# Layer 1's scores from stacked high queries: one pass of 308 columns and two of 154

## The diff under test

In layer 1 the high query of a pair is written twice. Then two transfers on chip cross the halves: stack e holds head e's high query on both halves of the partitions. The second part of the keys' tile no longer holds the low keys block-diagonally; it holds for each head the high keys on one half of the partitions and the low keys on the other, 128 rows by 154 columns. The scores are the low query (both heads) against the block-diagonal high keys, 308 columns, and then for each head its stack of 128 rows against its stacked keys, 154 columns. The high-high and high-low products of one head are so summed in one pass. Layer 1's buffers of probabilities go from 4 to 3, the places of its items are set anew, and the stage before it makes a second copy of the high keys.

```diff
@@ -82,7 +82,7 @@
 
 UNITS = TILES
 GROUP = KC
-PROBS, NORMED, QUERIES, CATS, RINGS, RESTS = 4, 3, 3, 6, (4, 6), 2
+PROB_SETS, NORMED, QUERIES, CATS, RINGS, RESTS = (4, 3), 3, 3, 6, (4, 6), 2
 DRAINED = dict(Q="Q_drained", XT="x_split", YT="y_split", SS="SS_drained", U="U_drained", PV="O_split", PR="rest_split")
 GENERIC = 3
 
@@ -96,17 +96,17 @@
 
 
 UNIT = (dict(S=-3.3, M=-3.1, E=-2.2, NR=-2.2, NP=-2.1, PT=-0.2, PH=0.4, PL=0.5),
-        dict(S=-3.3, M=-2.7, E=-2.1, NR=-1.5, NP=-3.1, PT=-0.1))
+        dict(S=-3.6, M=-2.6, E=-2.1, NR=-1.3, NP=-2.5, PT=-0.2))
 PAIR = (dict(Q=-6.8, QE=-6, QL=-6, PV=2.4, OH=2.9, OL=3.3),
-        dict(Q=-6.7, QE=-5.9, QL=-5.7, PH=1.7, PL=2.0))
+        dict(Q=-8.5, QE=-7.3, QL=-6.8, QC=-6.5, PH=1.5, PL=2.4))
 DUO = (dict(),
-       dict(PR=2.7, RH=3.4, RL=3.7, PV=(4.4, 5.1), OH=(5.3, 5.8), OL=(5.9, 6.2)))
+       dict(PR=2.5, RH=3.1, RL=4.3, PV=(4.6, 5.2), OH=(5.4, 5.8), OL=(6.3, 6.3)))
 QUAD = (dict(WO=3, each=0.9, RD=6.3),
-        dict(WO=3.3, each=1.0, RD=6.5))
+        dict(WO=2.9, each=0.1, RD=6.2))
 TILE = (dict(XT=(-8.5, -7.9), XH=(-8, -7.7), XL=(-7.9, -7.8), LD=(-16.7, -15.5), LN=(-14.2, -11.5), LP=(-11.5, -10.5), LR=(2.7, 4.3), BI=(6.7, 9.6)),
-        dict(XT=(-9.1, -7.7), XH=(-8.6, -7.5), XL=(-8.1, -7.1), LD=(-15.8, -14.4), SS=(-14.1, -10.9), SD=(-13.0, -10.1), BI=(-4.9, -3.2)))
+        dict(XT=(-10.7, -9.1), XH=(-9.9, -9), XL=(-9.6, -8.6), LD=(-18.1, -14.5), SS=(-16.2, -13), SD=(-14.3, -12.3), BI=(-3, -2.3)))
 DONE = (dict(RN=0.1, RP=0.55, RQ=1.25, RS=2.95, YT=2.3, YH=2.8, YL=3, ST=3, U=4.7, UE=5.6),
-        dict(RN=1.0, RP=0.35, RQ=2.05, RS=2.35, RT=2.85, ST=3.5))
+        dict(RN=0.9, RP=-0.35, RQ=1.05, RS=2.75, RT=2.95, ST=6))
 
 
 def places(layer):
@@ -274,6 +274,11 @@
 def keys_low(nc, x, bias, dst, high):
 
     return nc.vector.scalar_tensor_tensor(out=dst, in0=x, scalar=bias, in1=high.bitcast(F32), op0=ALU.add, op1=ALU.subtract)
+
+
+def stacked_keys(l, u, e, part, batch):
+
+    return l["kbd"][HD * part:HD * part + HD, batch, u, 1, KEYS * e:KEYS * e + KEYS]
 
 
 def by_batch(x):
@@ -765,7 +770,7 @@
     def _(pool):
         zero = Chain(pool, zeroed)
         for e in range(2):
-            off = l1["kbd"][HD * e:HD * e + HD, 0, :, :, KEYS * (1 - e):KEYS * (1 - e) + KEYS]
+            off = l1["kbd"][HD * e:HD * e + HD, 0, :, 0, KEYS * (1 - e):KEYS * (1 - e) + KEYS]
             zero.then(nc.gpsimd.memset(off.bitcast(F32), 0.0))
         nc.gpsimd.memset(ones[:], 1.0).then_inc(consts, 1)
         pool.wait_ge(consts, 1)
@@ -882,7 +887,8 @@
             x = job_bank(n)
             for e in range(2):
                 rows = slice(HD * e, HD * e + HD)
-                keys_low(nc, x[rows, 0:KEYS], bk[rows, i:i + 1], head_keys(l1, i, e, 1, 0), head_keys(l1, i, e, 0, 0))
+                keys_low(nc, x[rows, 0:KEYS], bk[rows, i:i + 1], stacked_keys(l1, i, e, 1, 0), head_keys(l1, i, e, 0, 0))
+                nc.vector.tensor_copy(stacked_keys(l1, i, e, 0, 0), head_keys(l1, i, e, 0, 0).bitcast(F32))
             keys_low(nc, x[:, SECOND:SECOND + KEYS].rearrange("p (a x) -> p a x", a=2), bk[:, i:i + 1],
                      late[:, i, 1].bitcast(F32R), late[:, i, 0].bitcast(F32R)).then_inc(keys_kept, 1)
 
@@ -962,13 +968,17 @@
         fresh = ring
     xt = [sb(name(f"xT_{x}"), [P, KC, BLOCK], F32R) for x in ("high", "low")]
     cat = [sb(name(f"catT_{x}"), [P, CATS, BLOCK], F32R) for x in ("high", "low")]
-    quads = layer == 1
+    quads, PROBS = layer == 1, PROB_SETS[layer]
     chunks = 2 if quads else 3
     pt = [sb(name(f"probsT_{x}"), [P, 2, chunks, BLOCK], F32R) for x in ("high", "low")]
     if quads:
         rest = [sb(name(f"rest_probsT_{x}"), [P, RESTS, 2, BLOCK], F32R) for x in ("high", "low")]
         rest_normed = sb(name("rest_normed"), [P, RESTS, TILES, P], F32)
-    qt = [sb(name(f"qT_{x}"), [P, QUERIES, BLOCK], F32R) for x in ("high", "low")]
+    if layer == 1:
+        qs = sb(name("qT_stacks"), [P, QUERIES, 3, BLOCK], F32R)
+        q_crossed = [sem(name(f"q_crossed{i}")) for i in range(QUERIES)]
+    else:
+        qt = [sb(name(f"qT_{x}"), [P, QUERIES, BLOCK], F32R) for x in ("high", "low")]
     probs = sb(name("probs"), [P, PROBS, PW], F32)
     normed = sb(name("normed"), [P, NORMED, chunks * P], F32)
     least = sb(name("least"), [P, 4, 2], F32)
@@ -1029,12 +1039,19 @@
                         sp.dma_start(cx[GAP * b:GAP * b + REM, 2, :], early["ctx"][b, MAIN:KEYS, :]).then_inc(keep["cx_in"], 16)
                     sp.dma_start(keep["bk"][:], early["bk"].rearrange("(c p) -> p c", p=P),
                                  allow_slow_non_contiguous=True).then_inc(keep["cx_in"], 16)
+            elif it.kind == "QC":
+                sp.wait_ge(s["Q_drained"], n + 1)
+                for e in range(2):
+                    rows, others = (slice(HD * x, HD * x + HD) for x in (e, 1 - e))
+                    sp.dma_start(qs[others, n % QUERIES, e, :].bitcast(F32), qs[rows, n % QUERIES, e, :].bitcast(F32)).then_inc(
+                        q_crossed[n % QUERIES], 16)
             elif it.kind == "KL":
                 u = n % per_block
                 sp.wait_ge(s["scores_ready"], UNITS * (n - per_block + 1))
                 for e in range(2):
-                    sp.dma_start(head_keys(l, u, e, slice(0, 2), 0).bitcast(F32),
-                                 l["kbd_dram"][HD * e:HD * e + HD, u].rearrange("p s a x -> p s (a x)")).then_inc(keys_in[u], 16)
+                    for part, copy in ((0, head_keys(l, u, e, 0, 0)), (0, stacked_keys(l, u, e, 0, 0)), (1, stacked_keys(l, u, e, 1, 0))):
+                        sp.dma_start(copy.bitcast(F32), l["kbd_dram"][HD * e:HD * e + HD, u, part].rearrange("p a x -> p (a x)")).then_inc(
+                            keys_in[u], 16)
             elif it.kind == "LR":
                 after(sp, s["out_ready"], it.nth - ring_tiles + 1)
                 after(sp, s["out_normed"], it.nth - ring_tiles + 1)
@@ -1084,14 +1101,26 @@
                 last.then_inc(s["Q_filled"], 1)
             elif it.kind == "S":
                 if j == 0:
-                    pe.wait_ge(s["Q_drained"], n + 1)
+                    if layer == 1:
+                        pe.wait_ge(q_crossed[n % QUERIES], 16 * 2 * (n // QUERIES + 1))
+                    else:
+                        pe.wait_ge(s["Q_drained"], n + 1)
                 after(pe, s["exp_done"], it.nth - 1)
                 resident = batch_of(block_of(n)) if layer == 0 else 0
                 if layer and j == 0 and block_of(n) == BLK_PER_BATCH:
-                    pe.wait_ge(keys_in[n % per_block], 16 * 2)
-                product(nc, S[it.nth % 2][:, 0:PAIRW], [q[:, n % QUERIES, P * j:P * j + P] for q in qt],
-                        [l["kbd"][:, resident, n % per_block, part, :] for part in range(2)], start=True, stop=True).then_inc(
-                    s["scores_ready"], 1)
+                    pe.wait_ge(keys_in[n % per_block], 16 * 6)
+                if layer == 1:
+                    q, bank_S = qs[:, n % QUERIES, :, P * j:P * j + P], S[it.nth % 2]
+                    high, stack = (l["kbd"][:, resident, n % per_block, part, :] for part in range(2))
+                    nc.tensor.matmul(bank_S[:, 0:PAIRW], q[:, 2, :], high, start=True, stop=False)
+                    for e in range(2):
+                        cols = slice(KEYS * e, KEYS * e + KEYS)
+                        last = nc.tensor.matmul(bank_S[:, cols], q[:, e, :], stack[:, cols], start=False, stop=(e == 1))
+                    last.then_inc(s["scores_ready"], 1)
+                else:
+                    product(nc, S[it.nth % 2][:, 0:PAIRW], [q[:, n % QUERIES, P * j:P * j + P] for q in qt],
+                            [l["kbd"][:, resident, n % per_block, part, :] for part in range(2)], start=True, stop=True).then_inc(
+                        s["scores_ready"], 1)
             elif it.kind == "PT":
                 side = it.nth % NORMED
                 pe.wait_ge(s["probs_normed"], it.nth + 1)
@@ -1163,8 +1192,12 @@
                 u = n % per_block
                 act.wait_ge(s["Q_filled"], n + 1)
                 after(act, s["scores_ready"], TILES * (n - QUERIES + 1))
-                nc.scalar.activation(qt[0][:, n % QUERIES, :], bank_of["Q", n, 0][:, 0:BLOCK], ACT.Identity,
-                                     bias=l["nbq"][:, u:u + 1]).then_inc(s["q_high"], 1)
+                if layer == 1:
+                    x = bank_of["Q", n, 0][:, 0:BLOCK].unsqueeze(1).to_broadcast([P, 2, BLOCK])
+                    nc.scalar.activation(qs[:, n % QUERIES, 0:2, :], x, ACT.Identity, bias=l["nbq"][:, u:u + 1]).then_inc(s["q_high"], 1)
+                else:
+                    nc.scalar.activation(qt[0][:, n % QUERIES, :], bank_of["Q", n, 0][:, 0:BLOCK], ACT.Identity,
+                                         bias=l["nbq"][:, u:u + 1]).then_inc(s["q_high"], 1)
             elif it.kind == "PH" and not quads:
                 act.wait_ge(s["pt_filled"], it.nth + 1)
```

(11 more changed lines are left out.)

## What the kernel has to compute

```python
q = (Q @ Wq + bq).reshape(b, lq, H, D_K)      # H = 16, D_K = 64
k = (K @ Wk + bk).reshape(b, lk, H, D_K)      # lk = 154
v = (V @ Wv + bv).reshape(b, lk, H, D_V)
scores = jnp.einsum('bqhd,bkhd->bhqk', q, k) / jnp.sqrt(jnp.float32(D_K))
scores = jnp.where(mask[:, None, None, :] == 0, -jnp.inf, scores)
alpha = jax.nn.softmax(scores, axis=-1)
out = jnp.einsum('bhqk,bkhd->bqhd', alpha, v).reshape(b, lq, H * D_V)
out = out @ Wo + bo + Q
return _layernorm(out, gamma, beta)
```

## Baseline

| | before |
|---|---|
| device time, median of 3 runs | 1261.22 us (1258.85 to 1261.35) |
| the profiled execution: time, span | 1261.65 us, 1259.8 us |
| TensorE busy, share of the span | 1205.4 us, 96% |
| VectorE | 872.4 us, 69% |
| ScalarE | 781.7 us, 62% |
| GpSimd | 736.8 us, 58% |
| mean granted TensorE clock | 0.98 |

### Profiler output for the unedited kernel

How to read it: one execution, slowest core, us unless ns; L and a number is a source line. 1 busy time by engine, 2 the same in 40 slices (tenths; PEclk the granted TensorE clock), 3 DMA queues, 4 the chain that set the end, 5 groups by cost and what they waited for, 6 DMA issues and landing times.

```text
span 1259.8 us, 27334 instructions
## 1 busy us (share of the span) xinstructions
PE 1205.4 (96%) x8195; PEld 1089.7 (86%) x8195; DVE 872.4 (69%) x2869; ACT 781.7 (62%) x2645; POOL 736.8 (58%) x1437
## 2 busy tenths in 40 slices
PE   3989999999999969899999999999999999999995
PEld 3689999999999957479999999999999999999994
DVE  4768777777777733867776776777677667767764
ACT  1356666666666615257666766776677677667772
POOL 5257887887887752033645654664565466456555
PEclk8989999999999988999999999999999999999999
DMA  7034122122221113520001100101110000011000
GB/s 232 34 118 155 52 68 77 60 68 68 68 63 57 51 50 99 106 68 1 9 27 35 35 10 26 36 9 52 50 35 10 27 34 16 21 35 35 10 10 34
DMA packets 44846, 64.56 MB, mean 51 GB/s; under 512 B 14773, under 2 KB 17077, under 8 KB 44701
## 3 DMA queue, kind: packets, MB, share of 16 engines
q1 hardware_dynamic: 41580, 62.56, 16.2%
q10 hardware_dynamic: 3121, 0.25, 0.2%
HBM read 44.76 MB, written 18.04 MB: 50 GB/s over the span
## 4 chain that ended last, share of the span: by engine, by line
PE 55%; POOL 1%; ACT 1%; DVE 0%; issue 0%; POOLq 0%; DVEq 0%
PE bank L194 15%; PE bank L195 15%; PE bank L196 15%; PE bank L1104 4%; PE bank L1068 2%; PE bank L1125 1%; PE bank L1126 1%; PE bank L1061 1%; PE bank L1111 1%; ACT rest_probsT_high_l L1182 0%; POOL ring_l L1365 0%; ACT probs_l L1201 0%; DVE rest_probsT_low_l L1251 0%; POOL ring_l L1355 0%; DVE ring_l L1291 0%
## 5 line engine op out<-in xcount | busy, mean ns | idle before, releaser
L1335 POOL TENSOR_TENSOR normed_l<-probs_l,inv_l 128x256 f32<-128x256 f32 x384 | 236.3, 615 | 357.4 <-DVE inv_l L1271 357.4
L1201 ACT ACTIVATE probs_l<-bank,least_l 128x154 f32<-128x154 f32 x768 | 292.6, 391 | 113.0 <-DVE least_l L1264 107.4
L1264 DVE CUSTOM_DVE_ANT_0 bank<-bank,mask 128x154 f32<-128x154 f32 x512 | 152.6, 340 | 143.1 <-PE bank L196 142.0
L194 PE MATMUL bank<-xT_high_l,wq_high 128*128 128x256 f32 x768 | 228.8, 298 | 3.7 <-DVE xT_low_l L1237 3.7
L196 PE MATMUL bank<-xT_high_l,wq_low 128*128 128x256 f32 x768 | 217.2, 283 | 0.0
L195 PE MATMUL bank<-xT_low_l,wq_high 128*128 128x256 f32 x768 | 217.2, 283 | 0.0
L194 PE MATMUL bank<-wo_high,catT_high_l 128*128 128x512 f32 x384 | 174.7, 455 | 3.8 <-DVE ring_l L1291 3.8
L1104 PE MATMUL bank<-ident,normed_l 128*128 128x128 f32 x896 | 160.0, 272 | 0.0
L1201 ACT ACTIVATION_READ_ACCUMULATOR probs_l<-bank,least_l 128x1 f32 x768 | 158.2, 206 | 0.0
L194 PEld LDWEIGHTS bank<-xT_high_l,wq_high 128*128 128x128 f32 x768 | 146.3, 191 | 10.0 <-issue 6.0
L195 PE MATMUL bank<-wo_low,catT_high_l 128*128 128x512 f32 x384 | 151.7, 395 | 0.0
(11 more groups left out here) (210 smaller groups left out, 3211.3 us busy)
## 6 DMA issues: line engine op xcount, KB each, us to landing
fresh<-in_x_dram SPq DMA_DIRECT2D x32, 256.0 KB, 2.7
ring_l<-in_x_dram SPq DMA_DIRECT2D x32, 256.0 KB, 3.0
x_dram<-out_l SPq DMA_DIRECT2D x32, 256.0 KB, 2.1
ring_l<-x_dram SPq DMA_DIRECT2D x32, 256.0 KB, 2.8
y_dram<-ring_l SPq DMA_DIRECT2D x32, 256.0 KB, 2.0
room<-in_W_qkv_dram SPq DMA_DIRECT2D x3, 1024.0 KB, 12.3
room<-in_Wk_dram SPq DMA_DIRECT2D x1, 2048.0 KB, 8.2
room<-in_Wv_dram SPq DMA_DIRECT2D x1, 2048.0 KB, 7.9
```

Of the source, the lines that this page charges most:

```text
L194: nc.tensor.matmul(out, sh, mh, start=start, stop=False)
L1201: last = nc.scalar.activation(probs[:, it.nth % PROBS, SECOND * h:SECOND * h + KEYS], S[it.nth % 2][:, KEYS * h:KEYS * h + KEYS], ACT.Exp, ...
L1264: last = nc.vector.tensor_tensor_reduce(out=cols, in0=cols, in1=l["mask"][:, batch_of(block_of(n)), :], scale=1.0, scalar=NO_KEY, op0=ALU. ...
L1335: nc.gpsimd.tensor_tensor(y[:, 0:2 * P].rearrange("p (h k) -> p h k", h=2), mains, by.unsqueeze(2).to_broadcast([P, 2, MAIN]), ALU.mult)
```

## Timing with the edit

Faster: a run takes 1.1% less time than it did.

| | before | after |
|---|---|---|
| device time, median of 4 runs | 1260.03 us (1258.25 to 1261.35) | 1245.14 us (1243.94 to 1247.64) |
| the profiled execution: time, span | 1261.65 us, 1259.8 us | 1243.94 us, 1242.1 us |

The ratio is 0.9885, with a 95% interval of 0.9864 to 0.9907: the kernel is faster by 14.9 us at the medians, about half of the 30 us that were forecast. The time lies within the stated range of 1220 to 1262 us, 14 us above the forecast of 1231 us.

The account below looks back on a forecast made before the run. The prediction took TensorE to bound layer 1, its time the sum of matmuls from start to start. 1261.2 - 34.6 (narrower score passes) + 5 (added on the path) gave about 1231 us, range 1220 to 1262 us.

Parts of the forecast that it names:

- the passes of the scores lie on the path: Layer 1 scores: three passes, 0.43 us a unit, become 0.297 us, removing 34.6 us over 256 units, all on the path.
- Writing the high queries twice on ScalarE and the two transfers on chip: Layer 1, off the path: ScalarE has 91 us of 300 free; queries made 4.9 slots ahead should cover both additions.
- The way to the slower side: Layer 1's narrow score passes: at quarter rate 0.275 us each, kernel about 1328 us; half rate 1261 us; slower's chance 0.20.
- The step that failed: Layer 1's narrow score passes: 154 columns priced at 0.076 us, weight loads said to keep up with passes of 0.065 us.
- the line through 256, 308 and 512 columns: Layer 1 matmuls, start to start: about 0.43 ns a column and 0.01 us more, giving 0.076 us for 154 columns.
- The smaller term: On the path, about 5 us added: sixteen small VectorE copies before layer 1, slightly exposed weight loads, more waits from less slack.

## Review

### Why the prediction was half right

**The main cause.** TensorE sets the pace in layer 1 (between 600 and 1200 us the trace shows no idle time on it), and each unit's scores went from three passes of 308 columns to one of 308 and two of 154. A pass of 154 does not cost its columns. It costs 0.11 us, the time in which the 128 stationary columns of the pass behind it are loaded. Three passes of 0.142 us (the median from start to start in the trace of before) became 0.142 + 2 x 0.11 = 0.362 us; that saves 0.064 us a unit and 16 us in 256 units, against a measured 14.9 us. With both narrow passes put back to 308 columns and all else of the change kept, the kernel took 1260.3 us against 1259.5 us before, so the passes' width is the whole net gain. With 76 columns in place of 154 it took 1244.4 us against 1245.1 us, so the columns are not what such a pass costs. With 64 stationary columns in place of 128 in the second of the two passes of 154, whose load runs under the first of them, it took 1234.0 us, and with 64 in the first, whose load runs under the pass of 308, 1243.0 us. So the load is the cost, where the pass ahead of it is too short to cover it.

**What held.** TensorE sets the pace of layer 1 and the passes of the scores lie on the path. Writing the high queries twice on ScalarE and the two transfers on chip that cross each pair's halves are hidden, but for one wait of 1.05 us at the first unit of layer 1: without them the kernel took 1244.1 us. The way to the slower side, narrow passes that stream at a half or a quarter of the rate, did not come about: with the load out of the way a pass of 154 columns took 0.07 us (the median from load to load with 64 stationary columns in the second), near the 0.076 us forecast for its columns.

**The step that failed.** The prediction put a pass of 154 columns at 0.076 us, by the line through 256, 308 and 512 columns. It saw that the load of weights might set a floor, and dismissed it: "The two transposes of 128 columns in 0.13 us say that a load of new weights can keep up with passes of 0.065 us." That reads the gap up to the next start and stops there. The wait for the load is shown in the pass behind: in the trace of before, the pass of 512 columns that follows those two transposes at 609.75 takes 0.32 us to its next start, where its neighbours take 0.23 us:

```profile
610.07 0.40 PE L195 MATMUL bank<-wo_low,catT_high_l 128*128 128x512 f32 x1
610.30 0.40 PE L196 MATMUL bank<-wo_high,catT_low_l 128*128 128x512 f32 x1
```

0.13 + 0.09 = 0.22 us is 0.11 us for each transpose. The floor stood in the trace of before. With 0.11 in place of 0.076 us in the sum, the forecast would have been 1261.2 - 16 = 1245 us before the 5 us set aside for the rest, of which the next paragraph tells.

**The smaller term.** About 5 us were set aside on the path for copies ahead of the layer, exposed loads and lost slack. With the passes at 308 the rest of the change cost between -0.9 and 1.5 us. Exposed loads were part of this term, and it had them far too small: they are the floor itself, at 0.034 us on each of 512 passes of 154 columns, some 17 us in all (an estimate from 0.11 - 0.076 us).

The Trainium skill, page "TensorE: Matmul & The Clock Gate", section "LDWEIGHTS (loading the stationary operand)", has a load last its stationary columns over 1.2 in ns, an estimate of 107 ns for 128, and with that as the floor an estimate of 0.142 + 2 x 0.107 = 0.356 us for the scores of a unit. The measured 0.11 us agrees.

### What to carry to other kernels

In a stretch that TensorE sets, where each pass loads stationary columns of its own, price a pass as the larger of two times: its moving columns, and the load of the stationary columns of the pass behind it. That is as far as the passes of this kernel show it. Here the load of 128 took 0.11 us, and cutting a pass's columns pays only down to where the two meet (some 230 by the line of 0.12 us at 256 columns and 0.43 ns a column, an estimate). Below that, what is left is a narrower stationary operand behind the pass (64 columns in one pass of each unit were worth 11 us here) or fewer passes, which no run tried. And when reading gaps between the starts of matmuls, sum over the narrow passes and the one behind them: a single gap can show 0.07 us for a pass that costs 0.11. Or read the starts of the weight loads, as below.

### What the runs showed of the hardware

What a weight load costs depends on the pass ahead of it. The scores of a unit are a pass of 308 columns and two of 154. With 64 stationary columns in the first pass of 154, behind the one of 308, the time fell by 2.1 us, within the runs' spread; with 64 in the second, behind one of 154, it fell by 11.1 us, as with 64 in both (10.4 us) but for the spread.

The starts of matmuls in the records do not show a wait for weights where it arises. Two passes of 154 take 0.18 us to the next start and two of 76 take 0.14 us, as if fewer columns were faster, and the pass of 256 behind them then takes 0.16 and 0.20 us in place of 0.12: the sum is 0.34 us both times.

The starts of the loads do show it, as each load starts with the pass ahead of it. From the load of the first narrow pass to that of the second are 0.141 us, under the pass of 308; from there to the load of the pass behind are 0.109 us, under the first narrow pass; and to the load after that 0.112 us, under the second (medians over the 121 units between 560 and 1210 us that passes of 256 follow). That is 0.362 us for the three passes. With 76 columns in place of 154 they are 0.141, 0.109 and 0.111 us, so the columns change nothing. With 64 stationary columns in the second narrow pass they are 0.141, 0.072 and 0.111 us: only the pass ahead of the shorter load got faster.
